# A graph network over 16 groups of graphs: the units of work in a new order, without a loop, and x in four buffers

## The chip, the cores and the metric

The kernel runs on one core of one Trainium2 chip. The metric is the time on the device in microseconds of one execution; less is better. Three runs of the kernel before gave 1505.91, 1506.07 and 1512.93 us, median 1506.07 us.

## The reference, cut to what matters

There are 128 graphs of 64 nodes with 256 features. Cut to its core:

```python
h = relu(layernorm(x))
for l in range(3):                               # one "unit" of the kernel is one l for one group of graphs
    s = h @ wi[l][:, None] + (h @ wj[l])[None, :] + b[l]
    p = softmax(where(mask, leaky_relu(s), -inf))
    u = layernorm(h + p @ h) * g1[l] + beta1[l]
    h = layernorm(u + gelu(u @ W1[l] + b1[l]) @ W2[l] + b2[l]) * g2[l] + beta2[l]
x = x + h
r = relu(layernorm(x))
out = x + r + r @ weights_summed_over_directions + bias[adj].sum(axis=2)
```

The mask is adj + identity > 0. The last line, `bias[adj].sum`, adds up a row of a table of 16 labels for each neighbour.

## The kernel before, in words

The rows of x (8192) are cut into 16 groups of 512 rows: four tiles of 128 rows (R = 4), eight graphs. A **unit** is one of the three layers (p = 0, 1, 2) of one group, so there are 48 units. The weights stay in SBUF, split into a high and a low half of 16 bits, and each product of the two-layer network is three matmuls of 16 bits: `first_product` (L885, eight chunks of the hidden layer) and `second_product` (L898, which lags three chunks).

Every engine runs the same body once for each **slot** j. In slot j five units are in work, at different stages. With `Unit(j + i)`: `e` (i = 3) is prepared if it is a first layer; `s` (i = 2) has its attention scores computed on VectorE; `w` (i = 1) is mixed with its neighbours, normalized and turned for the products; `now` (i = 0) goes through the two products; `v` (i = -1) gets its last normalization and its x is written by GpSimd. A slot has eight steps c = 0..7, and the order of the work within a step is written out by hand for each engine. Semaphores join the engines.

Some slots carry work that is due only for first or last layers:

- **e starts** (`e.starts()`, the first layer of a group is three slots away): the mask `off` is made on VectorE (L796, L799), and x is normalized on ScalarE (L610).
- **entry** (`j in MEASURED_IN`): x_in of a coming group is loaded by SyncE and its statistics are taken on VectorE at the end of the slot (L818, L842).
- **load slot** (`v.ends()`, one slot after a group's last unit): SyncE loads x again and the transposed adjacency (L407, L410); GpSimd adds beta2 to it (L478) and writes x2, the group's result before the last map (L513, L517). Before it writes into one of the two x2 buffers it waits for the result of the group two before (L509).
- **label slot** (`a2.ends()`, two slots after): VectorE takes the statistics of x2 (L717), casts the adjacency to 16 bits (L773) and makes eight one-hot masks of it, four in step 5 and four in step 6 (L777). ScalarE normalizes x2 (L618). TensorE counts the labels at step 7 (L1000).
- **map slot** (`a3.ends()`, three slots after): TensorE turns the normalized rows (L908) and multiplies them by the last map (L977, L979). VectorE makes their low half (L723) and the result (L806), which SyncE stores (L415).

On VectorE, the work that comes in every slot is: the dot products of `s` (L710), `u` (L733), its statistics, `y` (L745), the scores (L753 to L762), the statistics of y, the sums of the softmax (L782), the low half of `ht` (L789), and the low half `act_lo` of each of the eight chunks (L832). On GpSimd it is: `diag` (L472), the two rstd and shift pairs (L451, L453), `hb` in two operations of about 2.5 us (L490, L496) and x in four (L513, L517). Step 0 on ScalarE has one copy of the turned probabilities, `pt` (L578); its start is used in this document as the beginning of a slot. Slot -1 begins at 32.4 us, slot 46 at 1410.3 us.

The order of the units before is made of **teams** of four groups: four first layers, four second, four third, and again. So the layers of one group are four slots apart, and the last units are those of slots 8 to 11, 20 to 23, 32 to 35 and 44 to 47. x stands in three buffers (`xs[j % 3]`), `off` in four. `program` writes out slots -3 to 11, runs slots 12 to 35 as two turns of a hardware loop of twelve slots, whose semaphore values are worked out in registers, and writes out slots 36 to 50.

Of the kernel before, what the change touches and what calls it, by code (L numbers as in the profile page):

```python
# [42 lines left out]
L = 3  # L43
# [7 lines left out]
TEAM = 4  # L51
TURN = L * TEAM
# [7 lines left out]

class Unit:

    def __init__(self, B, j, units):
        self.B, self.j, self.units = B, j, units
        self.fixed = isinstance(B, int)
        self.p = j // TEAM % L

    def there(self):  # L70
        return not self.fixed or 0 <= self.B * TURN + self.j < self.units

    def group(self):
        return self.B * TEAM + (self.j // TURN * TEAM + self.j % TEAM)

    def turns_of_two(self):

        return self.B * (TEAM // 2) + ((self.j // TURN * TEAM + self.j % TEAM) // 2 + 1)

    def ends(self):  # L80

        return self.p == L - 1 and self.there()

    def starts(self):

        return self.p == 0 and self.there()

    def done(self, each, n=0):


        if not self.fixed:
            return self.B * (TURN * each) + (self.j * each + n)
        k = self.B * TURN + self.j
        return min(max(k, 0), self.units) * each + (n if self.there() else 0)


def gnn_block(nc, x, adj, adjt_g, attn_w, attn_b, w1, b1, w2, b2, g1, g1_row, beta1, beta1_row, g2, beta2, wl, lab, out):
# [7 lines left out]
    with ctx:  # L105
# [49 lines left out]
        off = [sb(f"off{i}", [P, R, N]) for i in range(TEAM)]  # L155

        xs = [sb(f"xs{i}", [P, R, D]) for i in range(3)]
# [148 lines left out]
        U = G * L  # L306

# [4 lines left out]
        MEASURED_IN = {-3: 1, -2: 2, -1: 3, 5: 12, 7: 13, 10: 14, 11: 15}  # L312
# [31 lines left out]
        def _(sp):  # L344
# [30 lines left out]
            def body(B, j):  # L375
                e, v, a3 = (Unit(B, j + i, U) for i in (3, -1, -3))
                coming = Unit(B, MEASURED_IN.get(j, -1), U)
                if j == -BEFORE:
                    sp.dma_start(x_in[e.j % 2][:, :, :], x_g[0]).then_inc(x_loaded[e.j % 2], 16)
                if j in MEASURED_IN and coming.there():  # L380

                    n = coming.group()
                    wait(sp, in_ready, (n - 1) * R)
                    sp.dma_start(x_in[coming.j % 2][:, :, :], x_g[n]).then_inc(x_loaded[coming.j % 2], 16)
# [12 lines left out]
                if j == -2:  # L397
                    load_w1(2)
                if e.fixed and B == 0 and j in W2_SLOTS:
                    load_w2(W2_SLOTS[j])  # L400
                if e.fixed and B == 0 and j == LAST_MAP_SLOT:
                    load_last_map()
                if v.ends():

                    n = v.group()
                    wait(sp, x_ready, Unit(B, j - 2, U).done(2, 2))
# [10 lines left out]
            program(sp, body)  # L417
# [4 lines left out]
        def _(pool):  # L422
# [32 lines left out]
            def body(B, j):  # L455
                a2, v, now, w, s, e = (Unit(B, j + i, U) for i in (-2, -1, 0, 1, 2, 3))
                if e.starts():
                    n = e.group()
                    pool.wait_ge(in_var, n * 2 + 2)

                    wait(pool, in_ready, (n - 1) * R)
                    scale_and_shift(LN_IN[e.j % 2], in_rstd, n * 2 + 1)
# [34 lines left out]
                if now.fixed and B == 0 and j == 1:  # L497
# [21 lines left out]
            program(pool, body)  # L519

        @block.scalar
        def _(act):
# [21 lines left out]
            def body(B, j):  # L544
                a3, a2, v, now, w, s, e = (Unit(B, j + i, U) for i in (-3, -2, -1, 0, 1, 2, 3))
                for c in range(C):
# [11 lines left out]
                    if now.there():  # L558

                        if now.fixed and c == 0:  # L560
                            act.wait_ge(b1_ready, now.p + 1)
# [42 lines left out]
                    if c in (1, 2) and e.starts():  # L604
# [3 lines left out]
                        wait(act, u_ready, upto(now, R))  # L608
                        for r in HALVES[c - 1]:
                            nc.scalar.activation(xs[j % 3][:, r, :], x_in[e.j % 2][:, r, :], ACT.Relu, bias=shift[:, LN_IN[e.j % 2], r:r + 1],  # L610
                                                 scale=rstd[:, LN_IN[e.j % 2], r:r + 1]).then_inc(in_ready, 1)
                    if c == (2 if now.there() else 6) and a2.ends():
# [4 lines left out]
                        for r in range(R):  # L617
                            nc.scalar.activation(last_n[:, r, :], x2[a2.j % 2][:, r, :], ACT.Relu, bias=shift[:, LN_LAST, r:r + 1],  # L618
# [4 lines left out]
                    if c == 2 and now.fixed and B == 0:  # L623
# [5 lines left out]
                    if c == 7 and now.fixed and B == 0 and j == LAST_MAP_SLOT:  # L629
                        prepare_last()  # L630

            program(act, body)

        @block.vector
        def _(dve):
# [59 lines left out]
            def body(B, j):  # L695
                a3, a2, v, now, w, s, e = (Unit(B, j + i, U) for i in (-3, -2, -1, 0, 1, 2, 3))
                for c in range(C):
                    if c == 0 and j == -2:
                        dve.wait_ge(attn_in, 16 * 2)
                    if c in (0, 1) and s.there():  # L700
# [3 lines left out]
                        else:  # L704
                            dve.wait_ge(x_ready, a2.done(2, c + 1))
                        for r in HALVES[c]:
                            for i in range(2):

                                wait(dve, dots_ready, s.done(2 * R, 2 * r + i - 1))
                                nc.vector.tensor_tensor_reduce(dots_junk[:, i, :], xs[s.j % 3][:, r, :], attn_r[:, s.p, i, :], 1.0 / SA,  # L710
# [3 lines left out]
                    if last_step:  # L714

                        dve.wait_ge(x_ready, a2.done(2, 2))
                        statistics(LN_LAST, x2[a2.j % 2], last_stats)  # L717
# [7 lines left out]
                    if mix_step:  # L725
# [4 lines left out]
                        for r in range(R):  # L730
                            if r % 2 == 0:
                                dve.wait_ge(mixed, w.done(2, r // 2 + 1))
                            nc.vector.scalar_tensor_tensor(out=u[:, r, :], in0=ps_a[r // 2][:, r % 2, :],  # L733
                                                           scalar=inv_sum[:, w.j % 2, r:r + 1], in1=xs[w.j % 3][:, r, :],
# [13 lines left out]
                    if c == 3 and s.there():  # L748
# [3 lines left out]
                        for r in range(R):  # L752
                            nc.vector.scalar_tensor_tensor(out=score[:, r, :], in0=ps_s[:, r * N:(r + 1) * N],  # L753
                                                           scalar=s_ij[:, s.j % 2, 0, r:r + 1], in1=off[s.j % TEAM][:, r, :],
# [37 lines left out]
                    if c == 5 and e.starts():  # L792
# [6 lines left out]
                        nc.vector.tensor_scalar(off[e.j % TEAM][:, :, :], adj_f[:, :, :], 0.0, MASKED, ALU.is_le, ALU.mult).then_inc(off_ready, 1)  # L799
                    if c in (5, 6) and a3.ends():  # L800
# [6 lines left out]
                                                       scalar=1.0 / (SL * SL), in1=x2[a3.j % 2][:, 2 * i:2 * i + 2, :],  # L807
                                                       op0=ALU.mult, op1=ALU.add).then_inc(result_ready, 1)
                    coming = Unit(B, MEASURED_IN.get(j, -1), U) if c == 7 else e
                    entry_step = c == 7 and j in MEASURED_IN and coming.there() or j == -BEFORE and c == 0  # L810
                    if entry_step:

                        ln = LN_IN[coming.j % 2]
                        n = coming.group()
                        dve.wait_ge(x_loaded[coming.j % 2], coming.turns_of_two() * 16)

                        wait(dve, in_rstd, (n - 1) * 2)
                        statistics(ln, x_in[coming.j % 2], in_stats)  # L818
# [39 lines left out]
                    if c == 7 and now.fixed and B == 0:  # L858
# [8 lines left out]
            program(dve, body)  # L867

        @block.tensor
        def _(pe):  # L870
# [43 lines left out]
            def body(B, j):  # L914
                a3, a2, v, now, w, s, e = (Unit(B, j + i, U) for i in (-3, -2, -1, 0, 1, 2, 3))
                for c in range(C):
                    if now.there():
                        if c == 0:
                            pe.wait_ge(ht_hi_ready, now.done(K, K))
                            pe.wait_ge(ht_lo_ready, now.done(K, K))  # L920
                            if now.fixed and B == 0:
# [18 lines left out]
                    if c == 1 and w.there():  # L940
# [4 lines left out]
                        else:  # L945
                            pe.wait_ge(x_ready, a3.done(2, 2))
                        wait(pe, u_ready, w.done(R))
                        a4 = Unit(B, j - 4, U)
# [4 lines left out]
                        for r in range(R):  # L953
                            mm = nc.tensor.matmul(ps_a[r // 2][:, r % 2, :], pt[:, r, :], xs[w.j % 3][:, r, :], start=True, stop=True)
# [50 lines left out]
                    if c >= FFN_LAG and now.there():  # L1005
                        if c == FFN_LAG and now.fixed and B == 0:
# [3 lines left out]
            program(pe, body)  # L1010
# [45 lines left out]
```

## Time and profile before

| | |
|---|---|
| median of three runs | 1506.07 us |
| the profiled execution, its own time | 1507.29 us |
| its span, first to last instruction | 1505.5 us |
| mean granted TensorE clock | 0.984 |
| instructions | 26811 |
| TensorE matmuls, ScalarE, GpSimd busy | 1338.5 us, 1018.9 us, 780.5 us |
| VectorE busy | 1292.6 us |

The span is 1.8 us shorter than the time of that execution, and that time is 1.2 us above the median. Busy time of an engine is the union of its instructions in the profile. Matmul ends are modelled, so a gap of TensorE is better seen in the starts of its instructions than in its busy share. A slot number is the j of the program.

### The profile page before, as it was taken

What the parts mean: (1) busy time and instruction counts of PE and PEld (TensorE: products, weight loads), DVE (VectorE), ACT (ScalarE), POOL (GpSimd) and SP (SyncE); (2) the same over time, 40 slices, a digit from 0 to 9 for tenths busy, and PEclk for the clock granted to TensorE, in tenths of its full rate; (3) what the DMA queues carried; (4) which work ended last, traced back from release to release, by engine and by line L of the source; (5) the groups of instructions that cost most, each with busy time, mean ns of one, the idle gap of its engine ahead of it and who ended that gap; (6) DMA issues with size and microseconds to landing.
All of it is one profiled execution on the core that took longest, in us unless ns stands there. A gap on an engine that the chain in (4) does not pass through costs nothing.

```text
span 1505.5 us, 26811 instructions
## 1 busy us (share of the span) xinstructions
PE 1338.5 (89%) x8768; PEld 919.1 (61%) x8768; DVE 1292.6 (86%) x3560; ACT 1018.9 (68%) x1677; POOL 780.5 (52%) x627
## 2 busy tenths in 40 slices
PE   5898888887988999898988999899898899999996
PEld 4566666554655766665655666566565576666653
DVE  6788788789998888788999788787999987878865
ACT  3577767776765776767866567768776677676752
POOL 2444645665543554655655345547655456465643
PEclk9999999999999999999999999999999999999998
DMA  7100100011100100001110010001110000000011
GB/s 252 47 1 1 42 1 1 19 53 40 39 22 15 46 2 1 1 22 32 46 42 22 15 39 1 1 1 39 42 40 33 15 15 1 1 1 22 22 37 62
DMA packets 42331, 42.82 MB, mean 28 GB/s; under 512 B 10800, under 2 KB 38480, under 8 KB 42192
## 3 DMA queue, kind: packets, MB, share of 16 engines
q1 hardware_dynamic: 42192, 41.09, 8.8%
q8 instruction: 73, 1.20, 0.3%
q14 instruction: 66, 0.54, 0.1%
HBM read 32.69 MB, written 8.39 MB: 27 GB/s over the span
## 4 chain that ended last, share of the span: by engine, by line
DVE 41%; ACT 23%; issue 21%; PE 8%; POOL 5%; DMA 1%; DVEq 0%; ACTq 0%; SPq 0%; POOLq 0%
DVE act_lo L832 11%; DVE stats L683 6%; DVE dots_junk L710 5%; ACT y L602 4%; ACT act L564 4%; DVE u L733 3%; DVE stage L777 3%; ACT L564 3%; DVE ht L789 3%; ACT L597 3%; POOL rstd L451 3%; PE ps_h L885 2%; ACT u L588 2%; PE ps_f L898 2%; ACT expd L597 2%
## 5 line engine op out<-in xcount | busy, mean ns | idle before, releaser
L885 PE MATMUL ps_h<-ht,w_hi 128*128 128x512 f16 x1536 | 460.6, 382 | 50.0 <-DVE ht L789 44.0
L898 PE MATMUL ps_f<-w_hi,act_hi 128*128 128x256 f16 x1536 | 422.4, 275 | 42.1 <-DVE y L745 42.0
L564 ACT ACTIVATE act<-ps_h,b_f 128x512 f32<-128x512 f32 x384 | 260.6, 679 | 244.0 <-PE ps_h L885 243.0
L898 PE MATMUL ps_f<-w_lo,act_hi 128*128 128x256 f16 x1536 | 421.8, 275 | 0.0
L898 PE MATMUL ps_f<-w_hi,act_lo 128*128 128x256 f16 x1536 | 421.7, 275 | 0.0
L832 DVE SCALAR_TENSOR_TENSOR act_lo<-act,act_hi 128x512 f16<-128x512 f32 x384 | 330.3, 873 | 12.8 <-ACT act_hi L568 8.2
L885 PE MATMUL ps_h<-ht,w_lo 128*128 128x512 f16 x768 | 292.8, 381 | 0.0
L451 POOL TENSOR_TENSOR rstd<-var,half 128x4 f32<-128x4 f32 x128 | 153.8, 1202 | 259.6 <-DVE neg_mean L693 259.6
L568 ACT ACTIVATE act_hi<-act 128x512 f16<-128x512 f32 x384 | 242.0, 630 | 27.4
L885 PEld LDWEIGHTS ps_h<-ht,w_hi 128*128 128x128 f16 x1536 | 148.7, 98 | 159.4 <-ACT act L564 28.2
L490 POOL TENSOR_TENSOR hb<-u,g_r 128x1024 f32<-128x1024 f32 x48 | 130.7, 2722 | 165.7 <-ACT u L588 165.7
L898 PEld LDWEIGHTS ps_f<-w_hi,act_hi 128*128 128x128 f16 x1536 | 151.1, 98 | 99.7 <-issue 33.2
L898 PEld LDWEIGHTS ps_f<-w_lo,act_hi 128*128 128x128 f16 x1536 | 151.4, 99 | 40.7 <-issue 0.6
L898 PEld LDWEIGHTS ps_f<-w_hi,act_lo 128*128 128x128 f16 x1536 | 151.4, 99 | 18.6
L472 POOL TENSOR_TENSOR diag<-delta,s_ij 128x256 f32<-128x256 f32 x48 | 40.3, 839 | 195.1 <-DVE s_ij L710 192.4
L789 DVE SCALAR_TENSOR_TENSOR ht<-ps_s,ht 128x512 f16<-128x512 f32 x48 | 32.8, 682 | 126.1 <-ACT ht L557 126.1
L551 ACT ACTIVATE u<-u,shift,rstd 128x256 f32<-128x256 f32 x96 | 52.4, 593 | 126.4 <-POOL shift L453 126.4
L885 PEld LDWEIGHTS ps_h<-ht,w_lo 128*128 128x128 f16 x768 | 75.6, 98 | 91.9 <-issue 2.2
L496 POOL TENSOR_TENSOR hb<-hb,c_r 128x1024 f32<-128x1024 f32 x48 | 118.0, 2458 | 0.2
L710 DVE CUSTOM_DVE_ANT_0 dots_junk<-xs,attn_r,attn_b_r 128x256 f32<-128x256 f32 x192 | 105.5, 549 | 2.3 <-issue 2.3
L602 ACT ACTIVATE y<-y,shift,rstd 128x256 f32<-128x256 f32 x192 | 99.0, 586 | 10.0 <-POOL shift L453 10.0
L692 DVE TENSOR_SCALAR var<-mv 128x4 f32<-128x4 f32 x128 | 100.9, 788 | 4.4
(107 smaller groups left out, 2247.1 us busy)
## 6 DMA issues: line engine op xcount, KB each, us to landing
x_in<-in_x SPq DMA_DIRECT2D x16, 512.0 KB, 4.3
stage<-in_x SPq DMA_DIRECT2D x16, 512.0 KB, 4.0
out<-stage SPq DMA_DIRECT2D x32, 256.0 KB, 2.2
stage<-in_w SPq DMA_DIRECT2D x6, 1024.0 KB, 8.7
adjt_in<-in_adj_t SPq DMA_DIRECT2D x32, 128.0 KB, 2.7
adj_in<-in_adj SPq DMA_DIRECT2D x16, 128.0 KB, 3.9
attn_r<-in_attn_w SPq DMA_DIRECT2D x1, 768.0 KB, 5.1
stage<-in_wl SPq DMA_DIRECT2D x1, 512.0 KB, 4.0
```

What stands on the lines that cost most here:

```text
L451: nc.gpsimd.tensor_tensor(rstd[:, ln, :], var[:, ln, :], half[:, :], ALU.pow).then_inc(done, 1)
L490: nc.gpsimd.tensor_tensor(hb[w.j % 2][:, :, :], h[:, :, :], rows_of(g1_r, w.p), ALU.mult).then_inc(hg_ready, 1)
L496: nc.gpsimd.tensor_tensor(hb[w.j % 2][:, :, :], hb[w.j % 2][:, :, :], rows_of(c1_r, w.p), ALU.add).then_inc(hb_ready, 1)
L564: nc.scalar.activation(act32[:, c % RING, :], ps_h[c % 2][:, :], ACT.Gelu, bias=b1_f[:, now.p, c:c + 1], scale=1.0 / (SA * SW)).then_inc(a ...
L568: nc.scalar.activation(act_hi[:, c % RING, :], act32[:, c % RING, :], ACT.Copy, scale=SA).then_inc(act_hi_ready, 1)
L602: nc.scalar.activation(xn[:, r, :], y[:, r, :], ACT.Identity, bias=shift[:, LN_Y, r:r + 1], scale=rstd[:, LN_Y, r:r + 1]).then_inc(xn_read ...
L683: nc.vector.bn_stats(stats[:, ln, r, :], of[:, r, :]).then_inc(done, 1)
L692: nc.vector.tensor_scalar(var[:, ln, :], mv[:, ln, :, 1], eps, scale, ALU.add, ALU.mult).then_inc(var_done, 1)
L710: nc.vector.tensor_tensor_reduce(dots_junk[:, i, :], xs[s.j % 3][:, r, :], attn_r[:, s.p, i, :], 1.0 / SA, attn_b_r[:, s.p:s.p + 1] if i = ...
L832: nc.vector.scalar_tensor_tensor(out=act_lo[:, chunk % RING, :], in0=act32[:, chunk % RING, :], scalar=SA, in1=act_hi[:, chunk % RING, :], ...
L885: mm = nc.tensor.matmul(ps_h[c % 2][:, :], a[:, v.p, k, c * P:(c + 1) * P], ht[v.j % 2][:, b, k, :], start=(k == 0 and n == 0), stop=(k == ...
L898: mm = nc.tensor.matmul(ps_f[r // 2][:, r % 2, :], a[:, c % RING, r * P:(r + 1) * P], b[:, v.p, c, :], start=(c == 0 and r % 2 == 0 and n ...
```

## The change

The order of the units comes from a string of 48 layers. A unit's group is how many units of its layer came before it. The last units now stand in slots 8, 10, 13, 15, 18, 21, 24, 27, 30, 33, 36, 40, 44, 45, 46 and 47. The layers of a group are four to six slots apart. Slots 15 to 35 repeat 2, 1, 0. The first 11 slots hold layers 0000 1101 212, the last seven 1112222.

All 54 slots are written out and the loop is gone. A small planner, `x_buffers`, hands each unit's x one of four buffers, and a unit's writer waits for the `u` that used the buffer last. `off` has five buffers, chosen by the group. The x_in of a group is loaded and measured four slots ahead of its first unit, where before a table said it. The work in each kind of slot, and its order on each engine, is the same.

```diff
-TEAM = 4
-TURN = L * TEAM
+TURN = 12
+OFFS = 5
+ORDER = "000011012120120210210210" "210210210210201021112222"
+LAYER = [int(c) for c in ORDER]
+NTH = [LAYER[:j].count(p) for j, p in enumerate(LAYER)]
+SLOT_OF = {(g, p): j for j, (g, p) in enumerate(zip(NTH, LAYER))}
...
+def x_buffers():
+    left, taken, freed = [], {}, {}
+    writes = sorted((j - 3 if p == 0 else SLOT_OF[g, p - 1] + 1, p > 0, j) for (g, p), j in SLOT_OF.items())
+    for slot, late, j in writes:
+        free = [i for i, until in enumerate(left) if until < slot or late and until == slot]
+        i = min(free, key=lambda i: left[i]) if free else len(left)
+        if i == len(left):
+            left.append(None)
+        freed[j] = 0 if left[i] is None else left[i] + 2
+        left[i] = j - 1
+        taken[j] = i
+    return taken, freed, len(left)
...
-        MEASURED_IN = {-3: 1, -2: 2, -1: 3, 5: 12, 7: 13, 10: 14, 11: 15}
+        MEASURED_IN = {SLOT_OF[n, 0] - 4: SLOT_OF[n, 0] for n in range(1, G)}
+        X_OF, X_FREED, XS = x_buffers()
...
-        def program(eng, body):
-            for j in range(-BEFORE, TURN):
-                body(0, j)
-            with eng.Fori(1, G // TEAM - 1) as B:
-                for j in range(TURN):
-                    body(B, j)
-            for j in range(TURN + AFTER):
-                body(G // TEAM - 1, j)
+        def program(body):
+            for j in range(-BEFORE, U + AFTER):
+                body(j)
...
                     if v.p < L - 1:
-                        to, rest = xs[j % 3], rows_of(beta2_r, v.p)
-                        wait(pool, u_ready, upto(now, R))
+                        to, rest = xs[X_OF[v.following().j]], rows_of(beta2_r, v.p)
+                        wait(pool, u_ready, X_FREED[v.following().j] * R)
                     else:
-                        to, rest = x2[v.j % 2], x_again[:, :, :]
+                        to, rest = x2[v.group() % 2], x_again[:, :, :]
                         wait(pool, result_ready, (v.group() - 1) * 2)
...
-                            dve.wait_ge(x_ready, a2.done(2, c + 1))
+                            dve.wait_ge(x_ready, s.previous().done(2, c + 1))
```

The table below is worked out from the string for both kernels. It lists the slots 9 to 45 by kind.

| kind | before | after |
|---|---|---|
| load slots | 9-12, 21-24, 33-36, 45 | 9, 11, 14, 16, 19, 22, 25, 28, 31, 34, 37, 41, 45 |
| label slots | 10-13, 22-25, 34-37 | 10, 12, 15, 17, 20, 23, 26, 29, 32, 35, 38, 42 |
| map slots | 11-14, 23-26, 35-38 | 11, 13, 16, 18, 21, 24, 27, 30, 33, 36, 39, 43 |
| e starts | 9-12, 21-24, 33-36 | 11, 14, 17, 20, 23, 26, 29, 32, 34, 36 |
| entry | 10, 11, 17, 19, 22, 23, 29, 31, 34, 35 | 10, 13, 16, 19, 22, 25, 28, 31, 33, 35 |

## Rows read from the trace of the kernel before

**Rows 1.** Page, part 1: busy us, share of the span, instructions
```profile
PE 1338.5 (89%) x8768; PEld 919.1 (61%) x8768; DVE 1292.6 (86%) x3560; ACT 1018.9 (68%) x1677; POOL 780.5 (52%) x627
```
**Rows 2.** Windows of the slots 34 to 39, 40 to 45, 30, 31 and 13
```profile
core 0: us, PE busy (x) PEld busy (x) DVE busy (x) ACT busy (x) POOL busy (x), PEclk, DMA share, GB/s
1057.80:1091.90 34.10, 29.61 (x180) 19.30 (x178) 33.58 (x97) 23.80 (x42) 20.60 (x18) 0.90 0.17 48
1091.90:1124.40 32.50, 31.09 (x211) 21.17 (x210) 32.05 (x90) 24.48 (x43) 16.83 (x15) 1.00 0.13 41
1124.40:1159.90 35.50, 31.55 (x212) 21.11 (x211) 35.05 (x92) 24.77 (x43) 20.47 (x17) 1.00 0.12 38
1159.90:1197.20 37.30, 31.34 (x211) 21.17 (x210) 36.92 (x94) 22.65 (x39) 17.58 (x15) 1.00 0.04 15
1197.20:1225.80 28.60, 28.60 (x200) 20.23 (x199) 22.72 (x59) 20.34 (x34) 13.98 (x11) 1.00 0.06 20
1225.80:1251.00 25.20, 24.50 (x169) 17.34 (x167) 21.12 (x58) 19.18 (x33) 14.29 (x11) 1.00 0.00 1
...
1251.00:1410.30 159.30, 147.75 (x998) 103.30 (x997) 134.85 (x367) 114.90 (x187) 91.05 (x68) 1.00 0.02 6
...
948.60:976.40 27.80, 24.89 (x169) 17.10 (x167) 23.50 (x68) 19.13 (x33) 14.12 (x11) 1.00 0.01 2
976.40:1003.20 26.80, 24.61 (x168) 17.16 (x166) 22.50 (x66) 19.05 (x32) 14.13 (x11) 1.00 0.00 1
...
438.40:478.80 40.40, 34.23 (x212) 22.07 (x211) 37.86 (x99) 22.63 (x39) 18.10 (x16) 0.92 0.04 14
```
**Rows 3.** Timeline, slot 37: start us, us, engine, line, operation, [idle before <-releaser]
```profile
1182.47 2.46 POOL L496 TENSOR_TENSOR hb<-hb,c_r 128x1024 f32<-128x1024 f32 x1
...
1185.03 1.58 POOL L513 TENSOR_TENSOR xs<-y,g_r 128x512 f32<-128x512 f32 x1
...
1185.41 5.31 DVE L777 TENSOR_SCALAR stage<-adjt_h,labels 128x512 f16<-128x512 f16 x4
...
1190.81 1.89 PE L1000 MATMUL ps_a<-stage,pick 128*48 128x512 f16 x8 [3.74 <-issue]
```
**Rows 4.** Timeline, slot 36: the second four masks, and GpSimd's first x
```profile
1152.26 1.13 DVE L777 TENSOR_SCALAR stage<-adjt_h,labels 128x512 f16<-128x512 f16 x4
...
1156.05 1.64 POOL L513 TENSOR_TENSOR x<-y,g_r 128x512 f32<-128x512 f32 x1 [5.06 <-DVE stage L806]
```
**Rows 5.** Waits, whole span: waiting engine, line <- releaser: us, times, longest
```profile
POOL x L513 <- DVE stage L806: 32.9, 7, 5.1
```
**Rows 6.** Timeline of slots 10, 13 and 34: masks, TensorE after its waits
```profile
357.39 5.30 DVE L777 TENSOR_SCALAR stage<-adjt_h,labels 128x512 f16<-128x512 f16 x4
...
362.75 3.56 PE L1000 MATMUL ps_a<-stage,pick 128*48 128x512 f16 x8 [4.50 <-DVE stage L777]
...
469.49 3.61 PE L1000 MATMUL ps_a<-stage,pick 128*48 128x512 f16 x8 [3.86 <-DVE stage L777]
...
1070.87 0.39 PE L898 MATMUL ps_f<-w_hi,act_hi 128*128 128x256 f16 x1 [4.02 <-DVE y L745]
...
1083.22 2.14 DVE L777 TENSOR_SCALAR stage<-adjt_h,labels 128x512 f16<-128x512 f16 x4
```
**Rows 7.** Timeline, VectorE's y in the slots 37, 39 and 41
```profile
1172.85 1.28 DVE L745 SCALAR_TENSOR_TENSOR y<-ps_f,hb 128x512 f32<-128x512 f32 x2
...
1233.27 1.28 DVE L745 SCALAR_TENSOR_TENSOR y<-ps_f,hb 128x512 f32<-128x512 f32 x2
...
1286.37 1.28 DVE L745 SCALAR_TENSOR_TENSOR y<-ps_f,hb 128x512 f32<-128x512 f32 x2
```
**Rows 8.** Groups by shape: busy us, mean ns | idle before
```profile
L690 DVE BATCH_NORM_AGGREGATE mv<-stats 128x2 f32<-128x6 f32 x512 | 47.5, 154 | 0.2
...
L683 DVE BATCH_NORM_STATS2 stats<-x 128x6 f32<-128x256 f32 x64 | 22.3, 408 | 6.5 <-POOL x L517 6.5
```
**Rows 9.** Window of the slots 9 to 45
```profile
305.68:1410.32 1104.64, 1004.52 (x6662) 688.21 (x6663) 980.25 (x2658) 774.10 (x1280) 595.02 (x466) 0.98 0.07 22
```

More of the change, by code:

```diff
@@ L58, with __init__, previous, following @@
 FFN_LAG = 3
+ORDER = "000011012120120210210210" "210210210210201021112222"
+LAYER = [int(c) for c in ORDER]
+NTH = [LAYER[:j].count(p) for j, p in enumerate(LAYER)]
+SLOT_OF = {(g, p): j for j, (g, p) in enumerate(zip(NTH, LAYER))}
 class Unit:
[L65 to L68, printed above, removed]
+    def __init__(self, j):
+        self.j = j
+        self.p = LAYER[j] if self.there() else None
     def there(self):
-        return not self.fixed or 0 <= self.B * TURN + self.j < self.units
+        return 0 <= self.j < len(LAYER)
     def group(self):
-        return self.B * TEAM + (self.j // TURN * TEAM + self.j % TEAM)
-    def turns_of_two(self):
-        return self.B * (TEAM // 2) + ((self.j // TURN * TEAM + self.j % TEAM) // 2 + 1)
+        return NTH[self.j]
+    def previous(self):
+        return Unit(SLOT_OF[self.group(), self.p - 1])
+    def following(self):
+        return Unit(SLOT_OF[self.group(), self.p + 1])
     def ends(self):
-        return self.p == L - 1 and self.there()
+        return self.there() and self.p == L - 1
     def starts(self):
-        return self.p == 0 and self.there()
+        return self.there() and self.p == 0
     def done(self, each, n=0):
[L91 to L94, printed above, removed]
+        return min(max(self.j, 0), len(LAYER)) * each + (n if self.there() else 0)
+def x_buffers():
[10 more added lines that the diff above has]
+    return taken, freed, len(left)
 def gnn_block(nc, x, adj, adjt_g, attn_w, attn_b, w1, b1, w2, b2, g1, g1_row, beta1, beta1_row, g2, beta2, wl, lab, out):
@@ L154, in gnn_block @@
         adj_f = sb("adj_f", [P, R, N])
-        off = [sb(f"off{i}", [P, R, N]) for i in range(TEAM)]
-        xs = [sb(f"xs{i}", [P, R, D]) for i in range(3)]
+        off = [sb(f"off{i}", [P, R, N]) for i in range(OFFS)]
+        xs = [sb(f"xs{i}", [P, R, D]) for i in range(x_buffers()[2])]
         s_ij = sb("s_ij", [P, 2, 2, R])
@@ L405, in body @@
                     n = v.group()
-                    wait(sp, x_ready, Unit(B, j - 2, U).done(2, 2))
+                    wait(sp, x_ready, Unit(j - 2).done(2, 2))
                     sp.dma_start(x_again[:, :, :], x_g[n]).then_inc(x_again_loaded, 16)
@@ L453, in scale_and_shift, with body @@
                 nc.gpsimd.tensor_tensor(shift[:, ln, :], neg_mean[:, ln, :], rstd[:, ln, :], ALU.mult).then_inc(done, 1)
-            def body(B, j):
-                a2, v, now, w, s, e = (Unit(B, j + i, U) for i in (-2, -1, 0, 1, 2, 3))
+            def body(j):
+                a2, v, now, w, s, e = (Unit(j + i) for i in (-2, -1, 0, 1, 2, 3))
                 if e.starts():
@@ L496, in body @@
                     nc.gpsimd.tensor_tensor(hb[w.j % 2][:, :, :], hb[w.j % 2][:, :, :], rows_of(c1_r, w.p), ALU.add).then_inc(hb_ready, 1)
-                if now.fixed and B == 0 and j == 1:
+                if j < TURN and j == 1:
                     pool.wait_ge(rows_scaled, 2)
@@ L542, in prepare_last, with body @@
                     nc.scalar.activation(to[rows, :], lab_f[rows, :], ACT.Copy, scale=SL).then_inc(wl_hi_ready, 1)
-            def body(B, j):
-                a3, a2, v, now, w, s, e = (Unit(B, j + i, U) for i in (-3, -2, -1, 0, 1, 2, 3))
+            def body(j):
+                a3, a2, v, now, w, s, e = (Unit(j + i) for i in (-3, -2, -1, 0, 1, 2, 3))
                 for c in range(C):
@@ L558, in body @@
                     if now.there():
-                        if now.fixed and c == 0:
+                        if j < TURN and c == 0:
                             act.wait_ge(b1_ready, now.p + 1)
@@ L607, in body @@
                         act.wait_ge(in_rstd, n * 2 + 2)
-                        wait(act, u_ready, upto(now, R))
+                        wait(act, u_ready, X_FREED[e.j] * R)
                         for r in HALVES[c - 1]:
-                            nc.scalar.activation(xs[j % 3][:, r, :], x_in[e.j % 2][:, r, :], ACT.Relu, bias=shift[:, LN_IN[e.j % 2], r:r + 1],
-                                                 scale=rstd[:, LN_IN[e.j % 2], r:r + 1]).then_inc(in_ready, 1)
+                            nc.scalar.activation(xs[X_OF[e.j]][:, r, :], x_in[e.group() % 2][:, r, :], ACT.Relu, bias=shift[:, LN_IN[e.group() % 2], r:r + 1],
+                                                 scale=rstd[:, LN_IN[e.group() % 2], r:r + 1]).then_inc(in_ready, 1)
                     if c == (2 if now.there() else 6) and a2.ends():
@@ L622, in body @@
                         prepare_w2(0, range(K))
-                    if c == 2 and now.fixed and B == 0:
+                    if c == 2 and j < TURN:
                         for k in range(K):
@@ L628, in body @@
                                 prepare_w2(W2_SLOTS[j - k], (k,))
-                    if c == 7 and now.fixed and B == 0 and j == LAST_MAP_SLOT:
+                    if c == 7 and j < TURN and j == LAST_MAP_SLOT:
                         prepare_last()
-            program(act, body)
+            program(body)
         @block.vector
@@ L693, in aggregate, with body @@
                 nc.vector.tensor_scalar(neg_mean[:, ln, :], mv[:, ln, :, 0], -1.0, None, ALU.mult).then_inc(var_done, 1)
-            def body(B, j):
-                a3, a2, v, now, w, s, e = (Unit(B, j + i, U) for i in (-3, -2, -1, 0, 1, 2, 3))
+            def body(j):
+                a3, a2, v, now, w, s, e = (Unit(j + i) for i in (-3, -2, -1, 0, 1, 2, 3))
                 for c in range(C):
@@ L716, in body @@
                         dve.wait_ge(x_ready, a2.done(2, 2))
-                        statistics(LN_LAST, x2[a2.j % 2], last_stats)
+                        statistics(LN_LAST, x2[a2.group() % 2], last_stats)
                     if c == 1 and a3.ends():
@@ L798, in body @@
                         dve.wait_ge(adj_f_ready, n + 1)
-                        nc.vector.tensor_scalar(off[e.j % TEAM][:, :, :], adj_f[:, :, :], 0.0, MASKED, ALU.is_le, ALU.mult).then_inc(off_ready, 1)
+                        nc.vector.tensor_scalar(off[e.group() % OFFS][:, :, :], adj_f[:, :, :], 0.0, MASKED, ALU.is_le, ALU.mult).then_inc(off_ready, 1)
                     if c in (5, 6) and a3.ends():
@@ L857, in body @@
                             nc.vector.tensor_scalar(row[:, 0:L - 1, :], row[:, 0:L - 1, :], SA, None, ALU.mult).then_inc(rows_scaled, 1)
-                    if c == 7 and now.fixed and B == 0:
+                    if c == 7 and j < TURN:
                         for k in range(K):
@@ L912, in _, with body @@
             pe.wait_ge(halves_set, 1)
-            def body(B, j):
-                a3, a2, v, now, w, s, e = (Unit(B, j + i, U) for i in (-3, -2, -1, 0, 1, 2, 3))
+            def body(j):
+                a3, a2, v, now, w, s, e = (Unit(j + i) for i in (-3, -2, -1, 0, 1, 2, 3))
                 for c in range(C):
@@ L920, in body @@
                             pe.wait_ge(ht_lo_ready, now.done(K, K))
-                            if now.fixed and B == 0:
+                            if j < TURN:
                                 pe.wait_ge(w1_lo_ready, K * (now.p + 1))
@@ L1005, in body @@
                     if c >= FFN_LAG and now.there():
-                        if c == FFN_LAG and now.fixed and B == 0:
+                        if c == FFN_LAG and j < TURN:
                             pe.wait_ge(w2_lo_ready, K * (now.p + 1))
                         second_product(now, c - FFN_LAG)
-            program(pe, body)
+            program(body)
 def kernel(x, adj, L0_gnn_attn_w, L0_gnn_attn_b, L0_gnn_W1, L0_gnn_b1, L0_gnn_W2, L0_gnn_b2, L0_gnn_g1, L0_gnn_beta1,
```

47 lines of the change are left out of this document (24 added, 23 removed).

## Prediction

> **What bounds the kernel now.** I read the busy shares first. TensorE 89% and VectorE 86% [rows 1] are too close for a mean to decide, so I cut the trace into slots [rows 2]. The reader is to see three kinds.
>
> - A plain slot without loop registers takes 26.55 us (six in 159.3). TensorE is busy for 24.6 of it. Inside the loop a plain slot takes 26.8, and one that follows an entry 27.8 [rows 2]. So the loop costs some 0.3 us a slot and an entry 0.9.
> - A map slot alone (38) takes 28.6 us, and TensorE is busy for all of it. The slot behind it (39) takes 25.2, since VectorE has come out early: its y starts 7.5 us into the slot, against 8.9 in a plain one [rows 7].
> - Label slots take 32.5 to 40.4 us, and VectorE is busy for nearly all of them.
>
> So a group's last work is paid for mostly in label slots, and the next look is at what ends one. In slot 37 the second four one-hot masks take 5.31 us, in slot 36 the same four 1.13 [rows 3, 4]. In slot 37 GpSimd's writing of x (L513) began 0.38 us before the masks. In slot 36 GpSimd stood idle for 5.06 us, held by the wait for the result of the group two before (L509). That wait came seven times, 32.9 us in all [rows 5], always where a load slot is a map slot too. It costs nothing to GpSimd's consumers, and keeps GpSimd off while VectorE makes masks.
>
> Behind the masks TensorE waits to count labels. It had waited 3.74, 3.86 and 4.50 us in slots 37, 13 and 10. After the last two its eight matmuls took 3.6 us in place of 1.89 [rows 3, 6]: the granted clock is half there (0.92 as mean of slot 13), 1.2 for 2.4 GHz. Slots 13 and 37 hold the same work but for that clock, and differ by 3.1 us [rows 2].
>
> **The change, part by part.** The amount of work is the same. Its place differs: label and map slots, which fell together in slots 11 to 13, 23 to 25 and 35 to 37, never do in slots 9 to 43 of the new order. I price each of the 37 slots from 9 to 45, against their 1104.6 us now [rows 9].
>
> *Map slots*, 12 of them: 28.6 each, as slot 38, is 343.2. They are bound by TensorE, and absorb an entry ahead of them.
>
> *Slots behind a map slot that carry no labels*: 25.2 each, as slot 39; ten, two of them behind an entry (14, 34) at 26.1, is 253.8. Load slots add GpSimd's L478 there, which slot 45 holds without being longer.
>
> *Plain slots*, 3 (9, 41, 45): 26.55 each, 79.7.
>
> *Label slots*, 12. None of them is a map slot, so I take slot 37 apart. From the start of y (12.95 us into the slot [rows 7]) to the end of the masks (1190.72) are 17.9 us, and from there to the next slot 6.5. So a label slot takes the start of its y plus 24.4. The start of y is 8.9 in a plain slot; the statistics of x2 come ahead of it, four of 408 ns and four aggregations of 154 ns [rows 8], some 2.2 us with their overlap: 11.1, and the slot 35.5. Five (10, 15, 35, 38, 42) are such: 177.5. Slot 12 follows a map slot: 7.5 + 2.2 + 24.4 = 34.1. Slot 17 follows one with an entry, 35.0. In slots 20, 23, 26, 29 and 32 the slot before took 25.2 for TensorE, while VectorE's own period was 26.55 and 0.9 for the entry: y starts at 7.5 + 27.45 - 25.2 = 9.75, plus 2.2, about 11.9, and the slot takes 36.3; five are 181.5. In all 428.1.
>
> The sum is 343.2 + 253.8 + 79.7 + 428.1 = 1104.8, against 1104.6: the slots without a loop gain what the separated label slots lose. The entries of slots 2 and 7 are new there and add 0.9 each: +1.9 in all.
>
> *The clock.* In a label slot without a map, TensorE reaches its wait for the masks earlier than in slot 37, and the masks come as late after y. So the wait is longer than 3.74 us in all twelve. Of the four slots with 5.3 us of masks (10, 13, 25, 37), three fell to the lower clock. They paid about 1.7 (slot 10: the counting matmuls alone), 3.1, 3.1 and 0 [rows 2, 3, 6], 2.0 on average. Slot 25 is as slot 13. Twelve times 2.0 is +24.
>
> *Masks against GpSimd.* This is where I choose. In the new order the group two before a load slot ended five slots or more earlier, so the wait of L509 is over long before, and GpSimd starts x as soon as `hb` (L496) is done and ScalarE has normalized y. In slot 37 that was at 12.2 us after the start of y, the masks came at 12.6. So I take 5.3 us for all twelve. The lower bound is 1.13 [rows 4], 4.2 us less a slot, and then no lower clock; slot 34, with 2.14 [rows 6], lies between. There TensorE had been slowed earlier in the slot and ScalarE's y came later. Slot 37 is nearest, because it is written out and has no wait of L509.
> What the trace shows, that masks beside GpSimd's operations take 5.3 us and else 1.13, the Trainium skill (SBUF — State Buffer, "Who interferes with whom") states as a rule: VectorE's `tensor_scalar` in its two-port modes and GpSimd share a pair of ports, and whoever issues first has it for the whole instruction while the other is fully blocked. By that rule a mask that issues first would cost nothing and GpSimd would wait instead. That is the second rival; the trace agrees with both halves, 5.31 in slot 37 and 1.13 in slot 36.
>
> *Buffers, loads, code.* The fourth x buffer and the fifth `off` only let writers go on: the planner gives out a buffer whose last `u` lies in the slot before or in the same slot ahead of the write, so I price the waits at nothing. The hidden bound is one GpSimd half of x. SyncE's order has stores of a map slot, then the load for an entry, then x again; each has most of a slot to land. More distance between layers removes no wait that ends last in a plain slot. The masks' cast still finds its adjacency loaded a slot earlier. Writing out 24 looped slots is in the sums above (0.3 each, 7 us); if it brought nothing, add 7. The tail (44 to 50) and slots -3 to 8 have the same work.
>
> **The sum.** The profiled execution took 1507.3. With +1.9 and +24 it is 1533.2. That execution is 1.2 above the median, so 1532.
>
> **The rivals.**
>
> 1. *Separated label slots with late masks and a falling clock* (above). For it: the four slots with 5.3 us of masks and the reason for the seven waits. Own range 1520 to 1545: a fall of 1.0 to 3.1 us a slot. Chance 0.50.
> 2. *The masks mostly come first*: faster. If ScalarE's y is 0.4 us later than in slot 37, the masks issue before GpSimd and take 1.1 to 2.1. Slots 34 and 22 did, with more on ScalarE. It decides from 0.4 us on. All twelve clean: 1532 - 24 - 12 x 4.2 = 1458; two thirds clean: about 1482. Against it: slot 10 had the same extra work and 5.3. Chance 0.18 for 1458 to 1498.
> 3. *A third of them clean*: 1532 - 8 - 16.8 = 1507, no change. The alignments can well differ by slot, as they do before. Chance 0.18.
> 4. *A second wait*: if a label slot behind an entry also makes TensorE wait long for y (4.02 us in slot 34, with a clock of 0.90 [rows 2, 6]), the clock falls twice there, 3.1 us more in six slots: 1551. Chance 0.09.
> 5. *The change does less than it says*: the loop was free, and the masks are as in 1: 1539. Chance 0.05.
>
> **How the numbers follow.** A measurement of this kernel can tell about 0.5% from no change, 7.5 us. Cases 1, 4 and 5 end slower than that, less a small part of 1: slower 0.62. Case 2 is faster: with the better end of 3, faster 0.21. The rest, 0.17, is within. The range is 1486 to 1551: it leaves out the far end of 2 and what lies beyond 4.
>
> **What would show it.** In the changed profile: map slots of 28.6 with TensorE busy throughout; slots behind them of 25 to 26; label slots of 35 to 38 with second masks near 5.3 us and TensorE waiting over 4 us ahead of its counting matmuls, these near 3.6 us; no wait of L513 for the result. I am wrong if the masks take 1.1 to 2.1 (case 2), if the counting matmuls stay at 1.9 us with a wait of 5 (the clock), or if map slots fall below 28.

## The result, and the profile after

The changed kernel takes 1519.22 us (median of ten runs, 1506.96 to 1521.94), the kernel before 1506.28 (ten runs). The ratio is 1.0075, with a 95% interval of 1.0056 to 1.0094: slower by 0.75%. The prediction was 1532, with a range of 1486 to 1551. The direction was right; the size, +26, was twice what was measured, +13. The profiled execution took 1521.14 us with a span of 1519.4, so +13.9 by the profiles.

The page of the changed kernel, part 1:

```profile
PE 1350.2 (89%) x8768; PEld 927.3 (61%) x8768; DVE 1286.7 (85%) x3560; ACT 1022.4 (67%) x1677; POOL 777.3 (51%) x627
```

The counts are those of before [rows 1]. VectorE is 5.9 us less busy, and the kernel is slower.

Windows of the changed kernel, cut as before where ScalarE starts `pt`. In the order of the lines: the slots 42 to 45 (label, map, behind a map, plain), 29 to 31 (label with e starts, map, behind a map), 35 (label), and 9 to 45 as a whole:

```profile
core 0: us, PE busy (x) PEld busy (x) DVE busy (x) ACT busy (x) POOL busy (x), PEclk, DMA share, GB/s
1308.06:1343.78 35.72, 28.60 (x180) 18.65 (x178) 34.02 (x97) 21.71 (x37) 16.86 (x15) 0.95 0.00 1
1343.78:1372.38 28.60, 28.60 (x200) 20.24 (x199) 21.81 (x53) 20.35 (x34) 13.38 (x10) 1.00 0.06 19
1372.38:1397.55 25.17, 24.47 (x169) 17.29 (x167) 21.10 (x58) 19.12 (x33) 14.23 (x11) 1.00 0.01 2
1397.55:1424.10 26.55, 24.62 (x169) 17.22 (x167) 22.47 (x62) 19.12 (x32) 17.09 (x13) 1.00 0.11 30
919.88:958.16 38.28, 30.29 (x180) 19.24 (x178) 36.50 (x106) 23.79 (x41) 17.85 (x17) 0.91 0.00 1
958.16:986.76 28.60, 28.60 (x200) 20.24 (x199) 21.80 (x53) 20.35 (x34) 13.37 (x10) 1.00 0.12 36
986.76:1011.93 25.17, 24.47 (x169) 17.30 (x167) 21.06 (x61) 19.11 (x32) 16.58 (x12) 1.00 0.23 60
1105.20:1138.26 33.06, 28.64 (x180) 18.93 (x178) 32.58 (x95) 21.82 (x38) 17.11 (x15) 0.95 0.00 1
305.54:1424.10 1118.56, 1015.75 (x6662) 696.26 (x6663) 972.57 (x2654) 773.40 (x1272) 589.21 (x464) 0.97 0.07 21
```

The reader is to see that the kinds behave as the rows of before said. A map slot takes 28.60 us with TensorE busy for all of it, the slot behind it 25.17, a plain one 26.55. What is long is the label slot: 35.7 us without e starts, 38.3 with them. The slots 9 to 45 took 1104.64 us [rows 9] and take 1118.56, which is all of the +13.9.

Inside two label slots of the changed kernel, from the timeline. First slot 42, then slot 29:

```profile
1328.60 3.06 POOL L512 TENSOR_TENSOR hb<-hb,c_r 128x1024 f32<-128x1024 f32 x1
...
1328.76 0.68 DVE L848 SCALAR_TENSOR_TENSOR act_lo<-act,act_hi 128x512 f16<-128x512 f32 x1
...
1329.37 6.33 DVE L793 TENSOR_SCALAR stage<-adjt_h,labels 128x512 f16<-128x512 f16 x4
...
1335.75 3.48 PE L1016 MATMUL ps_a<-stage,pick 128*48 128x512 f16 x8 [4.50 <-DVE stage L793]
...
944.77 5.30 DVE L793 TENSOR_SCALAR stage<-adjt_h,labels 128x512 f16<-128x512 f16 x4
...
950.13 3.56 PE L1016 MATMUL ps_a<-stage,pick 128*48 128x512 f16 x8 [4.49 <-DVE stage L793]
```

The second four masks take 5.3 to 6.3 us in ten of the twelve label slots from 10 to 42, and 4.2 in slots 17 and 20, where the `act_lo` ahead of them takes 1.75 in place of 0.68. In slot 42 they begin while `hb` (L512) is still at work, and meet the writing of x after it; in slot 29 they meet the writing of x alone. TensorE waits about 4.5 us for them (6.2 in slots 17 and 20, 1.8 in slot 35). The counting matmuls take 3.2 to 3.6 us in eleven of the twelve, as in slots 10 and 13 of before [rows 6]: the lower of the two clocks. In slots 23, 26, 29 and 32 the clock had fallen once already, behind a wait of 3.5 to 3.6 us for y. In slot 29:

```profile
932.50 0.27 PE L914 MATMUL ps_f<-w_hi,act_hi 128*128 128x256 f16 x1 [3.50 <-DVE y L761]
...
933.36 0.42 PE L914 MATMUL ps_f<-w_lo,act_hi 128*128 128x256 f16 x1
```

The wait of GpSimd for a result, 32.9 us before [rows 5], is nearly gone. In the waits of the changed kernel:

```profile
POOL x L529 <- DVE stage L822: 2.3, 1, 2.3
```

### The profile page after: what moved, and what is told of

Same layout as the page of the kernel before. It is cut to its first block, busy times and chain, and to the rows that moved or that the text cites. A ratio compares the mean times of both kernels' runs of the same rounds, so it can differ in the third digit from the quotient of the medians.

```text
span 1519.4 us, 25549 instructions
## 1 busy us (share of the span) xinstructions
PE 1350.2 (89%) x8768; PEld 927.3 (61%) x8768; DVE 1286.7 (85%) x3560; ACT 1022.4 (67%) x1677; POOL 777.3 (51%) x627
## 4 chain that ended last, share of the span: by engine, by line
DVE 38%; PE 34%; ACT 14%; issue 9%; POOL 3%; DMA 1%; SPq 0%; ACTq 0%; DVEq 0%; POOLq 0%
PE ps_f L914 12%; PE ps_h L901 11%; DVE act_lo L848 9%; DVE stage L793 6%; DVE stats L699 6%; DVE dots_junk L726 4%; DVE u L749 3%; ACT y L618 3%; PE ps_a L1016 3%; ACT act L580 3%; DVE ht L805 2%; PE ps_a L993 2%; PE ps_a L970 2%; ACT L613 2%; ACT L580 2%
## 5 line engine op out<-in xcount | busy, mean ns | idle before, releaser
L848 DVE SCALAR_TENSOR_TENSOR act_lo<-act,act_hi 128x512 f16<-128x512 f32 x384 | 312.1, 824 | 12.3 <-ACT act_hi L584 8.2
L512 POOL TENSOR_TENSOR hb<-hb,c_r 128x1024 f32<-128x1024 f32 x48 | 120.5, 2511 | 0.2
L970 PE MATMUL ps_a<-xs,pt 128*128 128x256 f32 x384 | 94.6, 391 | 5.0 <-ACT pt L594 5.0
```

The lines of the kernel that those rows point to most:

```text
L512: nc.gpsimd.tensor_tensor(hb[w.j % 2][:, :, :], hb[w.j % 2][:, :, :], rows_of(c1_r, w.p), ALU.add).then_inc(hb_ready, 1)
L848: nc.vector.scalar_tensor_tensor(out=act_lo[:, chunk % RING, :], in0=act32[:, chunk % RING, :], scalar=SA, in1=act_hi[:, chunk % RING, :], ...
```

## The experiments

Times are medians, and ratios are those to the kernel before on the same chip. My theory: masks collide with GpSimd, and the wait that they cause lowers TensorE's clock. The rivals: the new program itself (no loop, new buffers) is what costs; the masks are long for another reason; the slow counting has nothing to do with the wait.

**e1: the order alone undone.** The changed program, with the old order of the units and the old entry slots.

```diff
-ORDER = "000011012120120210210210" "210210210210201021112222"
+ORDER = "000011112222" * 4
-        MEASURED_IN = {SLOT_OF[n, 0] - 4: SLOT_OF[n, 0] for n in range(1, G)}
+        MEASURED_IN = {-3: 1, -2: 2, -1: 3}
+        MEASURED_IN.update({12 * t + j: 12 * t + k for t in range(G // 4 - 1) for j, k in ((5, 12), (7, 13), (10, 14), (11, 15))})
```

> The changed program with the old order of the units and the old entry slots: only the loop is gone, and x and the masks are in the new buffers. If the loop registers cost about 0.3 us a slot, this is 7 us faster than before, near 1499, with plain slots of 26.55 everywhere and label slots as before; then the new order itself costs about 20 us. Rival (the loop was free and what the change costs is the writing out or the buffers): 1506 or more, up to 1519.

It took 1502.83 us, ratio 0.9966 (0.9952 to 0.9981). So the written-out program, with its new buffers, is a little faster than the loop, and the new order costs the rest: about 16 us against e1. Plain slots fell to 26.55 us as expected, but two label slots became longer. Windows of e1, the slots 22 and 25, and the masks and GpSimd's first x of slot 22:

```profile
689.52:728.10 38.58, 29.86 (x180) 19.42 (x178) 38.06 (x104) 23.78 (x42) 21.35 (x19) 0.91 0.18 52
794.70:833.62 38.92, 32.94 (x211) 21.56 (x210) 37.87 (x99) 22.66 (x39) 18.25 (x16) 0.96 0.05 15
```

```profile
714.63 1.60 POOL L530 TENSOR_TENSOR x<-y,g_r 128x512 f32<-128x512 f32 x1 [0.28 <-ACT y L619]
...
715.03 5.31 DVE L794 TENSOR_SCALAR stage<-adjt_h,labels 128x512 f16<-128x512 f16 x4
```

In the loop, slots 22 and 34 took 34.1 us with 2.1 us of masks [rows 2, 6]. In slot 34 GpSimd's first x began 0.6 us behind the masks of 1083.22 [rows 6]:

```profile
1083.80 1.42 POOL L513 TENSOR_TENSOR x<-y,g_r 128x512 f32<-128x512 f32 x1 [1.25 <-ACT y L602]
```

In e1, in slot 22, it starts 0.4 us ahead of them. The masks take 5.3 us there and 4.2 in slot 34 (behind an `act_lo` of 1.75), and the slots take 38.6 and 39.9. So what had spared them was 0.6 us.

**e2: GpSimd's x behind the masks.** One wait more in the changed kernel.

```diff
                         wait(pool, result_ready, (v.group() - 1) * 2)
+                    if a2.ends():
+                        pool.wait_ge(onehot_ready, a2.group() * 2 + 2)
                     for i in range(2):
```

> The changed kernel, and in label slots GpSimd writes x only after VectorE's eight masks are done (one wait more). If GpSimd's L513 and L517 are what lengthens the masks, their last three take 0.3 us each, the masks end 3.3 to 4.2 us earlier, TensorE's wait for them falls to about 1 us, the counting matmuls take 1.9 us in place of 3.5 and a label slot is 5 to 6 us shorter in all twelve: 1519 - 60 = about 1455 to 1465. Rival (the masks are long for another reason, or the later x is needed): masks stay at 5.3 to 6.3 us, or a wait for x appears in the slot behind, and the time is 1519 or more.

It took 1459.55 us, ratio 0.9689 (0.9669 to 0.9710): 60 us less than the changed kernel, as expected. The timeline of slot 29, which had 5.30 us of masks, and its window:

```profile
908.52 1.13 DVE L795 TENSOR_SCALAR stage<-adjt_h,labels 128x512 f16<-128x512 f16 x4
...
909.71 1.91 PE L1018 MATMUL ps_a<-stage,pick 128*48 128x512 f16 x8 [0.31 <-DVE stage L795]
...
909.78 1.26 POOL L531 TENSOR_TENSOR xs<-y,g_r 128x512 f32<-128x512 f32 x1 [1.94 <-DVE stage L795]
```

```profile
883.64:916.09 32.45, 28.63 (x180) 18.89 (x178) 31.97 (x92) 23.78 (x41) 17.74 (x16) 0.95 0.00 1
```

The same masks take 1.13 us. GpSimd gives up 1.94 us, and in the slots 9 to 45 no engine shows a wait for its x. TensorE waits 0.31 us in place of 4.49 and counts at the full clock; the 0.95 of this slot is the fall behind the wait for y. In the six label slots without e starts the masks still take 3.2 us, since they begin beside `hb`.

**e3: the idle time alone.** TensorE does needless work while it waits, in slots that have a `now`.

```diff
-                        pe.wait_ge(onehot_ready, g * 2 + 2)
                         wait(pe, u_ready, upto(w, R))
+                        for i in range(20 if now.there() else 0):
+                            nc.tensor.matmul(ps_counts[now.there()], w2_hi[:, 0, 0, 0:LO + LABELS], w1_hi[:, 0, 0, 0:ROWS], start=True, stop=True)
+                        pe.wait_ge(onehot_ready, g * 2 + 2)
```

> The changed kernel, and TensorE does 20 needless matmuls of 512 columns into the counting bank, about 4.3 us, while it waits for the masks. If the idle time is what lowers the clock, the counting matmuls take 1.9 us in all label slots but the masks stay as long: a label slot is 1.5 to 2.7 us shorter, 1519 - 19 = about 1500. Rival (the slow matmuls have another reason): counting stays at 3.5 us and the time at 1519 or above.

It took 1508.56 us, ratio 1.0007 (0.9994 to 1.0020), so 11 us less than the changed kernel where 19 were expected. Slot 38 shows the effect alone: the masks take 6.34 us as before, the counting matmuls 1.91, and the slot 34.09 in place of 35.72.

```profile
1198.80 6.34 DVE L793 TENSOR_SCALAR stage<-adjt_h,labels 128x512 f16<-128x512 f16 x4
...
1205.19 1.91 PE L1018 MATMUL ps_a<-stage,pick 128*48 128x512 f16 x8
...
1177.49:1211.58 34.09, 31.39 (x200) 20.31 (x198) 33.68 (x96) 21.70 (x37) 16.25 (x14) 1.00 0.01 1
```

In slots 20, 35 and 42 the gain was small or negative (37.5, 35.2 and 35.5 us against 38.9, 33.1 and 35.7): there the filling ended 1.2 to 4.1 us after the masks. By the profiles the slots 9 to 45 are 16.3 us shorter than in the changed kernel, and what follows them, where slots 46 and 47 are filled too, is 2.0 longer.

**e4: the same wait as e2, in the old order.** The edit of e2 in the program of e1.

> The program of the first run (old order, no loop) with the same wait for the masks. Only the slots 10, 22, 34 and 13, 25, 37 can gain, since in the others the wait for the result keeps GpSimd off: four slots of 4.2 us and their clock, two or so of 1 us: 20 to 28 us below the first run, about 1475. If so the new order with the wait (about 1460) would beat it; rival: the orders are equal once the masks are clean.

It took 1475.11 us, ratio 0.9785 (0.9765 to 0.9805), as expected. So clean masks gain 28 us in the old order and 60 in the new, because the old one had a collision in six slots and a wait that kept GpSimd off in the other six.

**e5: hb behind the masks too.** The wait stands ahead of the second half of hb (L512), in place of ahead of x.

```diff
+                if a2.ends():
+                    pool.wait_ge(onehot_ready, a2.group() * 2 + 2)
                 if w.there():
                     pool.wait_ge(hg_ready, w.done(1, 1))
```

> The changed kernel, and in label slots GpSimd waits for the eight masks ahead of the second half of hb (L512 of the changed program), so that neither it nor the writing of x runs beside them. With e2 the mask or the off that meets hb still waited for its end: 3.2 us for four masks, or 2.3 for off. If the port is all there is to it, that falls to 1.1 and 0.3 us, 2.1 us less in all twelve label slots: 1459.6 - 25 = about 1435 if VectorE goes on setting the slot, and 1445 if TensorE's wait for y takes part of it back. Rival (hb comes too late for the y of the next slot, since GpSimd now does everything behind the masks): as e2 or slower, 1460 or more.

It took 1454.15 us, ratio 0.9631 (0.9594 to 0.9668): the fastest, 5 us below e2 by the medians and 9 by the ratios, where 15 to 25 were expected. By the profiles none of that lies in the slots 9 to 45 (1060.4 us, in e2 1060.0), so a gain from `hb` is not shown. The masks take 1.14 us, as expected, but TensorE is not freed by that. Windows of the slots 38 and 42, which hold the same work:

```profile
1141.04:1172.23 31.19, 28.57 (x180) 18.94 (x178) 28.95 (x83) 21.83 (x38) 16.26 (x14) 0.95 0.00 1
1252.58:1282.09 29.51, 26.89 (x180) 18.30 (x178) 27.91 (x81) 21.71 (x38) 15.00 (x13) 1.00 0.01 1
```

Each slot is TensorE's busy time plus its wait of 2.62 us for y: 28.57 and 2.62, and 26.89 and 2.62. The mean clock is 0.95 in the one and 1.00 in the other, and 1.7 us lie between them.

**e7: the same wait in the old order.**

> The same wait ahead of hb in the old order without a loop. 1475 in e4; off or a mask met hb in all twelve label slots there too, so again about 2 us each: about 1450. The new order, if e5 gives 1435 to 1445, stays the faster by about 10 us; rival: with clean masks the two orders give the same time, since in the old one TensorE's map work lies under VectorE's.

It took 1462.41 us, ratio 0.9697 (0.9669 to 0.9725). About 1450 was expected. The new order stays ahead, by 8 us (by the profiles 4.9 of them in the slots 9 to 45).

**e8: TensorE's wait for y filled, on top of e5.**

```diff
+                        if c == FFN_LAG and a2.ends():
+                            pe.wait_ge(act_ready, now.done(C, c))
+                            for i in range(12):
+                                nc.tensor.matmul(ps_h[(c + 1) % 2][:, :], w2_hi[:, 0, 0, 0:P], w1_hi[:, 0, 0, 0:ROWS], start=True, stop=True)
```

> The kernel of e5, and in label slots TensorE does 12 needless matmuls of 512 columns, some 2.6 us, ahead of the second product's wait for y, into a bank whose values ScalarE has already taken. In e5 the masks are no longer waited for and eleven of twelve label slots take 1.7 us more than slot 42, the only one in which the clock stayed up: that clock falls in the 2.6 to 3.5 us for y. If idle time alone does it, all twelve label slots take about 29.5 (without e starts) or 30.4 us, and the time is 1454 - 18 = about 1436. Rival (the fall is not tied to that wait, or the filling delays the products by as much as it saves): 1450 or more.

It took 1455.49 us, ratio 0.9682 (0.9654 to 0.9709): the label slots did as expected, and the expected time of about 1436 did not come. Windows of the slots 29, 30 and 31 in e8:

```profile
877.76:908.21 30.45, 29.53 (x192) 19.47 (x190) 29.44 (x90) 23.69 (x42) 15.49 (x15) 1.00 0.01 1
908.21:937.48 29.27, 28.88 (x200) 20.14 (x199) 25.79 (x65) 20.12 (x34) 15.89 (x13) 1.00 0.07 23
937.48:963.72 26.24, 24.63 (x169) 17.23 (x167) 22.13 (x66) 19.12 (x32) 16.54 (x12) 1.00 0.24 72
```

The three take 86.0 us together. In e5 they took 32.07, 28.60 and 25.35, which is 86.0 as well. Counted from the start of slot 29, y of slot 30 starts at 41.58 us in e5 and at 41.59 in e8, though slot 29 itself is 1.6 us shorter in e8: VectorE's own chain sets that start, and what the filled label slot gives, the map slot and the one behind it take back. So the fallen clock hid under VectorE in such a stretch.

This is not the whole of it. By the profiles the twelve label slots together are 20.5 us shorter than in e5, and the other slots take back 12.1 of them: the slots 9 to 45 take 1052.0 us, in e5 1060.4. What follows slot 45, where slots 46 and 47 are filled too, is 5.3 us longer (95.2 and 89.9), and the stretch ahead of slot 9, the same work in both, 2.5. So the filling is worth 8.4 us in the slots 9 to 45 and costs 5.3 behind them. What filling the slots up to 42 alone would give stays open.

**e6: the term that I had mis-sized most.** In the old order without a loop, the half of the result that VectorE computes in step 5 goes behind that step's act_lo.

```diff
-                    if c in (5, 6) and a3.ends():
+                    if c == 6 and a3.ends():
...
                         nc.vector.scalar_tensor_tensor(out=act_lo[:, chunk % RING, :], in0=act32[:, chunk % RING, :], scalar=SA,
...
+                    if c == 5 and a3.ends():
```

> The program of e1 (old order, no loop), and the half of the result in step 5 is computed behind that step's act_lo in place of ahead of it. If that half is why the masks of a slot that is both label and map end 17.8 us after y and those of a label slot alone 16.6, act_lo now issues before GpSimd's hb in the slots 13, 25 and 37, their masks end at about 16.7 to 17.3 and the slots are 0.5 to 1.1 us shorter, with the time 1 to 4 us below e1, about 1500. Rival (the 1.2 us come from the rest of the map work): the masks end at 17.8 as before and the time is that of e1, 1503.

It took 1494.87 us, ratio 0.9912 (0.9883 to 0.9941), 8 us below e1. The masks of slot 25, and its window, where e1 had 38.92 us and a clock of 0.96:

```profile
817.78 5.74 DVE L794 TENSOR_SCALAR stage<-adjt_h,labels 128x512 f16<-128x512 f16 x4
...
823.63 1.89 PE L1026 MATMUL ps_a<-stage,pick 128*48 128x512 f16 x8 [2.61 <-issue]
...
793.79:830.00 36.21, 31.37 (x211) 21.18 (x210) 35.83 (x94) 22.67 (x40) 17.94 (x15) 1.00 0.05 16
```

Counted from the start of y, the masks of slots 13, 25 and 37 end at 16.7 us; in e1 they ended at 17.9. That 1.1 us shortens TensorE's wait from 3.75 to 2.61 us. In slots 13 and 25 the clock stays up as well, and they are 2.7 us shorter; in slot 37 it fell this time, and that slot is 0.5 us longer. Slot 10 was 3.7 us shorter too: ScalarE's y came 0.8 us later there, and some of its four masks ran ahead of GpSimd. So of the 8 us only a part is the step that I asked about; the end of the masks is the clean reading.

## Why the prediction was right and where it was wrong

The step that failed is the price of a label slot, "the start of its y plus 24.4", with 2.0 us for the clock on top. The 24.4 came from slot 37, which is a label and a map slot at once, and the 2.0 from a mean over four slots of before. Over the twelve separated label slots the first was too high by 5.4 us in its end of the masks, and the clock by 4.2. The mechanism of the first case held.

**Kinds of slots: right, but for one slot.** Map slots 28.6 against 28.60, slots behind them 25.2 against 25.17, the same with an entry before 26.1 against 26.10, plain 26.55 against 26.55. Slot 22, behind a map slot, took 26.1 in place of 25.2. There GpSimd's L494 (L478 of before), which I had taken to cost nothing in such slots, came 1.3 us late behind its load and ran beside an `act_lo` that took 1.63 us.

**Masks against GpSimd: right.** I chose 5.3 us for all twelve; they took 5.3 to 6.3 in ten and 4.2 in two. e2 shows by holding GpSimd back that it is the cause. Slot 34 of before, my nearest case for the other side, was no longer so in the old order without the loop (e1). In slots without e starts the masks met `hb` first; the prediction had named the writing of x alone.

**The end of the masks: mis-sized.** I took 17.9 us from the start of y from slot 37, which is a label and a map slot. Where e starts is absent it is 16.7 (slots 10, 12, 15, 38, 42; 15.7 in slot 35). In slot 37 the half of the result pushes act_lo behind the start of hb, so that act_lo waits for it, and the masks wait behind act_lo. The row of slot 37 of before, whose hb started at 1182.47 [rows 3]:

```profile
1183.24 2.25 DVE L832 SCALAR_TENSOR_TENSOR act_lo<-act,act_hi 128x512 f16<-128x512 f32 x1
```

It takes 2.25 us where 0.68 is usual. Without the map work act_lo starts earlier and runs unhindered, as in slot 42 above, and e6 shows the same by moving the half away. The term is worth -8.1 us over six slots; where e starts the end was at 18.1 to 18.4, +2.7 over the other six.

**The clock: right in kind, mis-sized.** I took 2.0 us a slot, a mean over four slots that held 3.1 twice and 0 once. The stretch from the end of the masks to the next slot, 6.5 us in slot 37, was 7.8 to 8.1 in eight slots, 8.7 to 9.5 in three, and 6.5 in slot 35: some 20 us above 6.5 in all, not 24. e3 shows that the wait is the cause.

**Entries: wrong by 1.9 us.** I added the entries of slots 2 and 7 and forgot that the old table had entries in slots 5 and 7. Slots 3 and 6 differ by +0.8 and -0.8 us.

Worked out: -5.4 for the end of the masks, -4.2 for the clock, -1.9 for the entries, -1.5 for starts of y a little earlier than I took them and +0.9 for slot 22 is -12.1, against the 12.0 between +25.9 and +13.9. It is an account of slots read from one trace, so it has to close but for the rounding.

**The rivals.** The mechanism was that of the first case, though the time of 1519 lies just below its own range of 1520 to 1545. The condition of the fourth case came too, and its price did not. In slots 23, 26, 29 and 32 the clock fell behind the wait for y and again behind the masks. Yet from the end of the masks to the next slot these take 8.1 us like slots 38 and 42, which had the second fall alone. The first fall is hidden, since TensorE then waits 4.5 us for the masks in any case. The second, third and fifth cases did not happen.

The Trainium skill (SBUF — State Buffer, "Who interferes with whom") says that VectorE and GpSimd share a pair of ports, and that where both need it the one that issues second waits for the whole instruction of the other. e2 agrees for VectorE: with GpSimd held back, masks of 5.30 us became 1.13. Slot 36, which the prediction names for the other half of that rule, had GpSimd idle and cannot show it; slot 42 above agrees with that half, with `hb` at 3.06 us beside an act_lo of 0.68.

## What to carry to other kernels

Before work is spread evenly over slots, ask what each piece ran beside. Here the label work had run beside map work, and beside a wait that kept GpSimd off; apart, each slot paid for its own limit, TensorE's in one and VectorE's in the other. Second, where VectorE and GpSimd collide, put one semaphore wait on the engine with slack: 60 us were gained that way, against 16 lost by the new order, and only then was the new order the better one (1460 against 1475 in e2 and e4, 1454 against 1462 in e5 and e7). Third, when a slot is taken apart to price its half, take also what that half had pushed behind something else.

## What the runs showed of the hardware that I had not expected

- In these traces fractions of a microsecond in the order of issue go with who pays. In slot 42 of the changed kernel act_lo started 0.16 us after hb by the profile, took its usual 0.68 us, and hb took 3.06 in place of 2.46 [rows 3]. In slot 37 of before, act_lo started 0.8 us after hb and waited for its end.
- TensorE's clock was seen at the lower level after waits of 2.6 us too (slot 38 of e5, mean clock 0.95), while slot 42 of the same run kept the full clock after the same wait, and slot 37 of before kept it after 3.74 us [rows 3]. What decides between them stays open.
- What a fallen clock costs depends on what ends last. In e3 its repair gave 11 us. In the changed kernel the fall behind y cost nothing in slots 23, 26, 29 and 32. In e8 the repair of that fall gave 8.4 us in the slots 9 to 45, nothing in the slots 29 to 31, and nothing in the whole time (+1 us).
